# Attention with four items per change of turn, and sums copied out of PSUM before they are normalised

## The diff under test

Four items and two units of scores go into one pair of turns, where it was two items and one unit: the order on TensorE is turn 0 of four items, scores u, wait, turn 1 of three items, scores u + 1, turn 1 of the fourth. VectorE copies the sums of OA and OB to a new buffer OS in SBUF and releases the banks with `o_free`; the normalisation is then one multiplication of 128 x 512 from SBUF. The ring has 12 slots and the lag is 8. Other edits move buffers and adjust counts of `norm`.

```diff
-RING = 10
-LAG = 7
+RING = 12
+LAG = 8
...
+        OS = at("OS", 196, [128, 512], F32)
...
             if turn == 0 and k in (0, 5) and (p or k):
-                t.wait_ge(norm, 4 * p + (2 if k else 0))
+                t.wait_ge(o_free, 2 * p + (1 if k else 0))
...
-        def pe_items(t, slot, turn):
-
-            x = (slot + turn) % 2
+        def pe_items(t, lo, hi, x, turn):
+
             mm = None
-            for kind, p, k in ITEMS[2 * slot:2 * slot + 2]:
+            for kind, p, k in ITEMS[lo:hi]:
...
-            for u in range(NSLOT + LAG):
-                if u == LAG:
-                    t.wait_ge(kv_ev, NROT + 4)
-                    t.wait_ge(vone, 1)
-                if u >= LAG:
-                    nt += pe_items(t, u - LAG, 0)
+            for u in range(LAG):
+                pe_scores(t, u)
+                pe_v3(t, 64 * u // LAG, 64 * (u + 1) // LAG)
+            t.wait_ge(kv_ev, NROT + 4)
+            t.wait_ge(vone, 1)
+            for u in range(LAG, NSLOT + LAG, 2):
+
+                g = (u - LAG) // 2
+                nt += pe_items(t, 4 * g, 4 * g + 4, g % 2, 0)
                 if u < NSLOT:
                     pe_scores(t, u)
-                if u < LAG:
-                    pe_v3(t, 64 * u // LAG, 64 * (u + 1) // LAG)
-                else:
-                    if nt:
-                        t.wait_ge(turned, nt)
-                    pe_items(t, u - LAG, 1)
+                if nt:
+                    t.wait_ge(turned, nt)
+                pe_items(t, 4 * g, 4 * g + 3, 1 - g % 2, 1)
+                if u < NSLOT:
+                    pe_scores(t, u + 1)
+                pe_items(t, 4 * g + 3, 4 * g + 4, 1 - g % 2, 1)
...
             v.transpose(SM[64:128, :], OB[0:64, :]).then_inc(n_t, 1)
+            v.tensor_copy(OS[0:64, :], OA[0:64, :])
+            v.tensor_copy(OS[64:128, :], OB[64:128, :]).then_inc(o_free, 1)
             v.wait_ge(n_t, n + 1)
...
             v.wait_ge(n_b, n + 1)
+            v.wait_ge(o_free, n + 1)
             o = p * NO + b * 512
-            v.tensor_tensor(AO[0:64, o:o + 512], OA[0:64, :], RB[0:64, :], ALU.mult).then_inc(norm, 1)
-            v.tensor_tensor(AO[64:128, o:o + 512], OB[64:128, :], RB[64:128, :], ALU.mult).then_inc(norm, 1)
+            v.tensor_tensor(AO[:, o:o + 512], OS[:], RB[:], ALU.mult).then_inc(norm, 1)
```

More of the change, by code:

```diff
@@ L128, in build_program @@
         ER = at("ER", 136, [128, RING * 1024], BF16)
[L129 to L137, removed]
+        QT = at("QT", 160, [128, 2 * 1024], BF16)
+        WQ = [at(f"WQ{i}", 164 + 4 * i, [128, 2048], BF16) for i in range(2)]
+        CQ = at("CQ", 172, [128, NO], F32)
+        SQ = at("SQ", 176, [128, NO], F32)
+        Q32 = at("Q32", 180, [128, NO], F32)
+        QS = at("QS", 184, [128, NO], F32)
+        Q1 = at("Q1", 188, [128, NO], F32)
+        SM = at("SM", 192, [128, 512], F32)
+        RB = at("RB", 194, [128, 512], F32)
+        OS = at("OS", 196, [128, 512], F32)
         WK = [at(f"WK{i}", 64 + 4 * i, [128, 2048], BF16) for i in range(4)]
@@ L141, in build_program @@
         SK = at("SK", 144, [128, S], F32)
-        K32 = [at(f"K32_{i}", 190 + 2 * i, [128, 512], F32) for i in range(4)]
+        K32 = [at(f"K32_{i}", 152 + 2 * i, [128, 512], F32) for i in range(4)]
         KS = [at(f"KS_{i}", 198 + 2 * i, [128, 512], F32) for i in range(4)]
@@ L217, in build_program @@
         norm = sem("norm")
+        o_free = sem("o_free")
         wo_in = [sem(f"wo_in{i}") for i in range(4)]
@@ L404, in pe_wo @@
                 else:
-                    t.wait_ge(norm, 4 * NP)
+                    t.wait_ge(norm, 2 * NP)
                     t.wait_ge(q_ev, NP)
@@ L412, in pe_wo @@
                             if n == 0 and p == 0:
-                                t.wait_ge(norm, 4 * NP - 4)
+                                t.wait_ge(norm, 2 * NP - 2)
                                 t.wait_ge(q_ev, NP)
@@ L417, in pe_wo @@
                                      start=(p == 0), stop=False)
-                    t.wait_ge(norm, 4 * NP - 2)
+                    t.wait_ge(norm, 2 * NP - 1)
                     for n in range(4):
@@ L1029, in _ @@
                 if k == 0:
-                    y.wait_ge(norm, 4 * NP)
+                    y.wait_ge(norm, 2 * NP)
                 if k >= 2 and k % 2 == 0:
```

## What the kernel has to compute

```python
q = rope(x @ Wq); k = rope(x @ Wk); v = x @ Wv            # 32, 8, 8 heads of 64
scores = einsum('bhqd,bhkd->bhqk', q, repeat(k, 4)) / sqrt(64)
probs = softmax(where(causal, scores, neg))
x = layernorm(x + einsum('bhqk,bhkd->bhqd', probs, repeat(v, 4)) @ Wo)
x = layernorm(x + ffn(x))                                 # silu(gate) * up, down
```

## The kernel as it stood

| | |
|---|---|
| median of 3 runs | 1535.1 us (1533.01 to 1707.23) |
| profiled execution, its own time | 1536.1 us |
| its span (slowest core) | 1533.9 us; cores 1527.7 to 1533.9 |
| PE busy | 1414.4 us (92%) |
| DVE busy | 928.8 us (61%) |
| ACT busy | 450.9 us (29%) |
| exp, L588, ACT | x272, 276.6 us, 1024 ns each; 83.6 us idle before it, on the scores |
| P.V, L364, PE, OA and OB | x768 each, 156.9 us each; waits for the normalisation L697 of 7.5 and 9.3 us |
| Q projection, L376, PE | x896, 123.9 us |
| 200 to 480 us | PE 88 to 94% busy, ACT 73 to 78%, DVE 62 to 67% |

### One profiled run, no edit

The page is one execution under the profiler, slowest core; times in us unless marked ns, Lnnn a source line. Parts: engine busy times, 40 slices in busy tenths (PEclk is TensorE's granted clock), DMA queues, the critical chain, the costliest instruction groups (busy, mean ns, idle before and its releaser), DMA issues.

```text
span 1533.9 us, 23214 instructions; the slowest of 8 cores (1527.7 to 1533.9 us)
## 1 busy us (share of the span) xinstructions
PE 1414.4 (92%) x8160; PEld 652.1 (43%) x8160; DVE 928.8 (61%) x1353; ACT 450.9 (29%) x527; POOL 202.5 (13%) x183
## 2 busy tenths in 40 slices
PE   2899889999998799879999999999999999999991
PEld 0344444444444344334444444444444444444440
DVE  0323266666666356667757757665766576657697
ACT  0121677777777511111011011101110111011155
POOL 4001123322221300000000000000000000000165
PEclk9999999999999799989999999999999999999996
DMA  9983053334221785655345346425542554265455
GB/s 186 201 139 68 16 84 59 62 75 68 45 56 50 121 209 180 187 97 107 69 74 105 69 84 110 83 55 90 103 83 55 96 100 81 55 102 99 130 177 206
DMA packets 54925, 154.76 MB, mean 101 GB/s; under 512 B 22048, under 2 KB 30496, under 8 KB 42528
## 3 DMA queue, kind: packets, MB, share of 16 engines
q0 software_dynamic: 26160, 98.71, 37.9%
q1 hardware_dynamic: 28656, 54.58, 11.7%
HBM read 218.41 MB, written 16.78 MB: 153 GB/s over the span
## 4 chain that ended last, share of the span: by engine, by line
PE 80%; DVE 9%; DMA 4%; ACT 3%; issue 2%; POOL 1%; SPq 0%; DVEq 0%; ACTq 0%; POOLq 0%
PE PB L473 35%; PE PB L515 15%; PE PY L426 6%; PE OA L364 4%; PE OB L364 4%; DMA XT<-x 3%; PE KB L303 3%; PE KB L300 3%; PE SC L338 3%; PE PQ L376 3%; DVE ST L907 2%; ACT ER L588 2%; DVE AO L697 1%; DMA QS<-Q 1%; DVE Y L902 1%
## 5 line engine op out<-in xcount | busy, mean ns | idle before, releaser
L473 PE MATMUL PB<-XV,VS 128*128 128x512 bf16 x1760 | 396.9, 380 | 14.7 <-DVE XV L725 14.7
L588 ACT ACTIVATE ER<-SC 128x1024 bf16<-128x1024 f32 x272 | 276.6, 1024 | 92.9 <-PE SC L340 83.6
L473 PEld LDWEIGHTS PB<-XV,VS 128*128 128x128 bf16 x1760 | 172.4, 98 | 223.5 <-issue 16.8
L515 PE MATMUL PB<-WD,At 128*128 128x512 bf16 x1156 | 251.5, 379 | 1.8 <-DVE Y L895 1.8
L515 PEld LDWEIGHTS PB<-WD,At 128*128 128x128 bf16 x1156 | 113.1, 98 | 138.4 <-issue 2.2
L614 ACT COPY TS<-PB 128x512 f32<-128x512 f32 x44 | 25.4, 576 | 489.8 <-PE PB L473 489.8
L364 PE MATMUL OB<-ER,VV 64*128 64x512 bf16 (+7 forms) x768 | 156.9, 325 | 11.9 <-DVE AO L697 9.3
L364 PE MATMUL OA<-ER,VV 64*128 64x512 bf16 (+7 forms) x768 | 156.9, 325 | 11.8 <-DVE AO L697 7.5
L473 PE MATMUL PB<-XV,RAW 128*128 128x512 bf16 x704 | 167.5, 381 | 0.0
L739 DVE TENSOR_TENSOR VS<-RAW 128x1024 bf16<-128x1024 bf16 x220 | 146.0, 684 | 6.1 <-DVE RAW L729 5.9
L682 DVE TENSOR_TENSOR ER<-ER,MSK 128x256 bf16<-128x256 bf16 (+1 forms) x144 | 71.0, 513 | 116.4 <-ACT ER L588 115.9
(11 more groups left out here) (101 smaller groups left out, 1347.5 us busy)
## 6 DMA issues: line engine op xcount, KB each, us to landing
RAW<-wgu POOLq DMA_DIRECT2D x44, 1024.0 KB, 8.9
WD<-wd POOLq DMA_DIRECT2D x14, 1024.0 KB, 14.2
XT<-x POOLq DMA_DIRECT2D x16, 512.0 KB, 55.8
WQ<-wq POOLq DMA_DIRECT2D x16, 512.0 KB, 6.5
QS<-Q SPq DMA_DIRECT2D x64, 128.0 KB, 4.6
WO<-wo POOLq DMA_DIRECT2D x32, 256.0 KB, 8.0
XR<-xo SPq DMA_DIRECT2D x8, 1024.0 KB, 5.4
x<-XR SPq DMA_DIRECT2D x8, 1024.0 KB, 4.6
```

The source lines that it names most:

```text
L473: mm = t.matmul(PB[bk + b][:], w, XV[xi][:, dc * 512:(dc + 1) * 512], start=(first and dc == 0), stop=(dc == 7), skip_group_check=True)
L515: mm = t.matmul(bank[:], At[:, s * NO + i * 128:s * NO + (i + 1) * 128], pe_wd(g, j, s), start=(s == 0), stop=(s == G2 - 1))
L588: a.activation(ER[:, er:er + 1024], SC[u % 2][:], AF.Exp, bias=np.float32(EXPB), scale=np.float32(0.125)).then_inc(expd, 1)
```

## Timing with the edit

The edit cost 1.7% of the run time.

The changed kernel takes 1563.97 us (median of 4 runs, 1555.87 to 1597.44) against 1534.59 us for the kernel before: a ratio of 1.0172, 95% interval 1.0129 to 1.0214. It is slower by some 26 us; whether by more than 2% is not settled. Executions in which a die ran at a lower granted clock are left out of the ratios, and because die 1 did so in every execution of the first four experiments (about 0.955 against 0.977), those four are judged by cores 0 to 3. In the profiled executions the mean span of the eight cores goes from 1529.8 to 1549.5 us (+19.7), that of the slowest core from 1533.9 to 1559.9 us (+26.0): the cores also lie further apart (1527.7 to 1533.9 before, 1542.3 to 1559.9 after). How far apart they lie changes from one execution to the next: in that of 1555.87 us they lay at 1548.2 to 1554.3 us, and the mean was 1551.5 us.

The account below looks back on a forecast made before the run. The prediction took the attention loop through norm, copy of Q, exchange and QT as the bound: 1.2 to 1.3 us more for about 13 periods, +16 us, less about 2 us, so 1535.1 + 14 = 1549 us, range 1528 to 1564.

Parts of the forecast that it names:

- The lag puts one more unit of scores into the loop: Attention, new pair's first scores to the norm: three units lie between, about 3.5 us in place of 2.4.
- With 8 the norm waits for the mask of unit 20: VectorE's order in attention: lag 8 puts that mask before the norm, so scores to norm take about 3.5 us, not 2.4.
- Copies add about 0.2 us ahead of the copy of Q: VectorE in attention: two copies of about 0.6 us, against one multiplication saved and one mask fewer, add about 0.2 us.
- It adds up to 22.44 us, so it is already as long as the period: Attention: the loop from scores through norm, copy of Q, DMA exchange and GpSimd to the next scores fills the 22.44 us period.
- The last two pairs win about 2 us: End of attention: the last two pairs of heads have no Q projection and gain about 2 us.
- The 2.1 us per period that the change removes from TensorE: Attention: fewer changes of turn save about 1.4 us, earlier freeing of OA and OB some 0.35 us twice per period.
- the prediction's way to the other side: Chain to QT has more slack than read; TensorE's stream stays the bound, keeping half or more of 2.1 us: about 1516 us.

Follow-up runs that it names:

- the first four experiments: Ring and lag alone (kernel before); VectorE's order one unit earlier, no second Wo half, no copies (changed kernel): mean spans 1546.3, 1547.9, 1537.8, 1551.2 us.

## Looking back

### Why the prediction was right on the side and too small in the size

The prediction said 1549 us in a range of 1528 to 1564; the measured median is 1563.97 us, inside the range by 0.03 us, which is luck: single executions took 1555.87, 1561.47, 1566.46 and 1597.44 us. The loss (29 us by the medians, 26 us by the ratio of 1.0172) is about twice the 14 us forecast. In what follows PQ is the pair of PSUM banks that the Q projection adds up in, QT what VectorE, the DMAs and GpSimd make of it for the scores, and the second norm of a pair is the one whose end lets VectorE turn to the copy of PQ. Point by point:

**The main cause.** In the changed kernel attention is paced by a loop over VectorE, the DMA queues and GpSimd, not by TensorE's stream: norm, copy of Q, exchange of halves, two GpSimd operations, scores of the next pair, norm. The lag of 8 puts one more unit of TensorE's work into it. Each period of a pair of heads grew from 22.39 to 23.84 us (means of eight cores). TensorE's waits for QT grew from 3.1 to 17.1 us on average (4.2 to 23.1 us on the profiled cores), and QT of the last pair is ready 19.7 us later on average (497.0 to 516.7 us). The feed-forward part starts 20.0 us later and the mean span of the cores is 19.7 us longer. With the wait for a new QT taken out of the changed kernel (the scores read old data), it ran in 1539.08 us, 0.2% above the kernel before.

**"The lag puts one more unit of scores into the loop" was right.** It was priced at 1.1 us per period. Measured from QT complete to the next norm: 4.83 us before, 5.93 us after. With ring and lag alone changed in the kernel before, the period on cores 0 to 3 was already 23.49 us in place of 22.42, and their mean span 17.2 us longer over all executions (13.0 us in the profiled ones); with the lag back at 7 in the changed kernel, and the ring left at 12, the period over eight cores was 22.76 us and the time 1546.53 us.

**"With 8 the norm waits for the mask of unit 20" was right, but it is not the mask that costs.** In the changed kernel the mask begins at 362.37 us and the norm right behind it at 362.57. Without that mask in front of it, the norm began 0.15 us after the last P.V product of its block in place of 1.05 us, and yet the stretch from QT to the norm shrank by 0.5 us only, other parts of the loop grew by as much, and the period stayed at 23.86 us. What did move with the lag is TensorE's share: from the first scores of a pair to the end of that P.V product it is 4.9 us with lag 8 and 3.7 us with lag 7 in the kernel with two items in a turn, 4.6 and 3.4 us with four (cores 0 to 3).

**"Copies add about 0.2 us ahead of the copy of Q" was a little low.** It became 0.37 us (4.69 to 5.06): the copies take 0.68 and 0.69 us, not 0.6. GpSimd's two operations also took 0.24 us longer, which the prediction did not have, and the exchange 0.27 us less. In sum 1.45 us per period where 1.2 to 1.3 us were forecast: some +19 us for 13 periods in place of +16.

**"It adds up to 22.44 us, so it is already as long as the period" does not follow.** This was said of the loop through QT. The parts were cut out of one stretch from norm to norm, so they add up to its length whatever sets it. In the kernel before, the scores waited for QT only 4 times in the 13 periods on core 0 and 3 times on core 1, so that loop only just closed. What had no slack in any of the 96 periods is a shorter path: the first product of a Q projection begins 2.50 us after the copy of Q began, as soon as VectorE has emptied PQ. For the copy that begins at 333.90 us on core 1 of the kernel before:

```profile
336.40 0.39 PE L376 MATMUL PQ<-XT,WQ 64*128 64x512 bf16 x2
```

It is 2.50 us in all 96 periods of the changed kernel too (2.51 here, copy at 343.46 us), where it shows as a wait:

```profile
345.97 0.39 PE L378 MATMUL PQ<-XT,WQ 64*128 64x512 bf16 x2 [2.00 <-DVE Q L672]
```

The kernel before lists no wait there because other products fill the time to within 0.2 us. The forecast of a loss stands all the same, since the lag lengthens the loop through QT beyond this one.

**"The last two pairs win about 2 us" missed a term.** Between QT of the last pair and the output projection the kernel did gain, 7.5 us (32.5 to 25.0 us). But GpSimd issues the second half of Wo only after that QT, and the load then takes longer than what is left of attention. On the profiled core, 12 matmuls run, then TensorE is idle until the load lands (timeline, TensorE, the changed kernel):

```profile
545.72 2.75 PE L416 MATMUL PY<-WO,AO 128*128 128x512 bf16 x12
558.21 13.47 PE L416 MATMUL PY<-WO,AO 128*128 128x512 bf16 x48 [9.75 <-DMA WO<-wo]
```

The first tile of the projection takes 22.4 us in place of 13.8 on average, so 8.6 us go back. With that half of the load left out, the tile took 13.8 us again (cores 0 to 3). The kernel before did not show it, but only just: its load landed at 528.5 us on average, 1.0 us ahead of the first matmul. The chain of waits of the changed kernel has it in one piece:

```profile
519.10 2.49 POOL QT L978
521.58 7.82 POOL WO L947 x15
529.40 28.68 DMA WO<-wo
...
558.21 13.47 PE PY L416 x48
```

**The slowest core adds some 6 us, in this execution.** The forecast had no term for how far the cores lie apart. The mean span grew by 19.7 us, that of the slowest, which is the metric, by 26.0 us. The cores were 6 us apart and are 18 us apart. They differ in when QT of the last pair came (511.9 to 521.6 us) and in how long Wo took: one core had no wait for it, another 10.2 us. In other executions of the changed kernel the slowest core lay 2.8 us (1555.87 us) and 15.1 us (1566.46 us) above the mean of the eight, which was 1551.5 and 1549.8 us: the loss in the mean repeats, this part does not.

**The 2.1 us per period that the change removes from TensorE were not to be had in any case.** So the prediction's way to the other side, about 1516 us with TensorE's stream as the bound, was not open either. Of the waits for OA and OB about 10 us went (16.7 to 6.6 us on average), but in the new order TensorE comes earlier to the next Q projection, and it waits for PQ to be evacuated: 24.2 us. With the scores reading old data, so that no loop through QT was left, that wait stayed and the period was 22.36 us, the old one. The shorter path accounts for it: norm to copy of Q 5.06 us (4.69 before), copy to the first product 2.50 (2.50), from there to the end of the last P.V product 13.75 (14.36), and to the next norm 1.05 (0.83). TensorE's part became 0.6 us shorter, and the copies and the mask in front of the norm took that back. No run takes this path away, so that it sets the period is read from its having no slack. Attention then ended 8 us earlier than in the kernel before (521.4 against 529.5 us), all of it won in the last two pairs, and the wait for Wo took it back (8.3 us on average). And the grouping by itself cost time: with lag 8 and no copies, four items in a turn had a period of 24.31 us, two items 23.49 us (cores 0 to 3).

**The clock is not the main cause.** Between 200 and 520 us TensorE was granted 0.98 to 0.99 before and 0.95 to 0.98 in the changed kernel. With ring and lag alone it was 0.98 to 0.99 and the period had grown by 1.07 us all the same; and in the changed kernel core 1 at 0.98 and core 4 at 0.96 had the same period (23.63 and 23.61 us).

What stays open: how much of the rest of the loss the lower clock took, why the exchange of halves took 0.3 us longer when VectorE's order was shifted, and 4.4 us by which attention was shorter with half of Wo left out, most of it ahead of that load.

### What to carry to other kernels

Before removing short waits of the busiest engine, follow every loop that comes back to it through slower engines and DMA queues; if one of them has no slack, the waits removed come back as one wait for it. That its parts add up to the period shows nothing, since they always do. What shows it is an operation that begins at the same distance behind what frees it in every period. A lag is not free buffering: each unit adds a unit of work between two points of such a loop, and a load that the program issues only behind the loop's last result moves with it and can come out of hiding. When an engine that finishes earlier opens the way to the next user of a buffer (here PQ), ask who empties it in time.

### What the runs showed of the hardware

A multiplication of VectorE that reads both operands from SBUF can be held up by GpSimd. In the changed kernel the multiplication of OS by RB (L703) took 0.69 us as a rule, but on the profiled core 1.02 us on average in 200 to 520 us and 2.68 us at most; before, with OA and OB in PSUM, it took 0.68 and 0.69 us for each half, beside GpSimd too. On all eight cores 74 of these multiplications began while GpSimd's first operation ran, and every one ended 0.55 us after that operation, however early it had begun: they took 1.09 to 2.87 us. Timelines of GpSimd and of VectorE, changed kernel:

```profile
374.07 2.35 POOL L975 TENSOR_TENSOR QS<-QS,SQ 128x1024 f32<-128x1024 f32 x1 [7.15 <-DMA QS<-Q]
376.62 2.55 POOL L978 TENSOR_TENSOR QT<-Q,QS 128x1024 bf16<-128x1024 f32 x1 [0.20 <-POOL QS L975]
```

```profile
375.75 1.22 DVE L703 TENSOR_TENSOR AO<-OS,RB 128x512 bf16<-128x512 f32 x1 [0.17 <-DVE RB L698]
376.89 2.37 DVE L686 TENSOR_TENSOR ER<-ER,MSK 128x128 bf16<-128x128 bf16 x1
```

The multiplication begins inside GpSimd's first operation, which ends at 376.42 us, and ends itself at 376.97; the mask begins inside the second, which ends at 379.17 us, and ends at 379.26, after 2.37 us where masks away from GpSimd take 0.22 to 0.29. The masks were held up so before the change too (up to 2.49 us); the multiplication was not. GpSimd's second operation, which began before the multiplication ended, is 2.55 us in place of 2.35. With the copies undone, GpSimd's pair took 4.91 us again, as before the change (5.12 us with them, the same four cores). The Trainium skill, page "SBUF — State Buffer", section "Who interferes with whom", says that a VectorE instruction with two inputs in SBUF contends with a GpSimd instruction that reads SBUF. The trace agrees, by the 0.55 us above. So the copies free PSUM early and pay for it with this contention.
